# Two graph layers on one core: one gathered tile of 32 fetched as 128 single-row copies, products a block ahead

**Profiler page.** How to read it: one execution, slowest core, us unless ns; L and a number is a source line. 1 busy time by engine, 2 the same in 40 slices (tenths; PEclk the granted TensorE clock), 3 DMA queues, 4 the chain that set the end, 5 groups by cost and what they waited for, 6 DMA issues and landing times.

```text
span 4019.5 us, 59570 instructions
## 1 busy us (share of the span) xinstructions
PE 2862.9 (71%) x15146; PEld 2384.5 (59%) x15147; DVE 1529.4 (38%) x6281; ACT 729.7 (18%) x1357; POOL 2998.7 (75%) x3227
## 2 busy tenths in 40 slices
PE   4656565666555655666578888887888888888787
PEld 3434443444444444444368877777777877888777
DVE  4333333333333333333443343333333333343333
ACT  3111111111111111111331111121112112211211
POOL 7777777777777777777567777777777777777776
PEclk9777767776777677777656667777777677666776
DMA  3222222222222222222232222222222222222221
GB/s 76 54 55 56 55 54 55 56 55 54 55 57 54 55 54 57 54 56 54 74 83 53 50 50 54 50 50 52 51 51 50 52 52 50 50 52 52 52 52 41
DMA packets 178094, 219.83 MB, mean 55 GB/s; under 512 B 61707, under 2 KB 127508, under 8 KB 178076
## 3 DMA queue, kind: packets, MB, share of 16 engines
q0 software_dynamic: 100352, 154.34, 19.1%
q1 hardware_dynamic: 77724, 65.27, 5.7%
HBM read 209.77 MB, written 9.60 MB: 55 GB/s over the span
## 4 chain that ended last, share of the span: by engine, by line
POOL 70%; issue 25%; PE 1%; DVE 1%; DMA 1%; POOLq 1%; ACT 1%; DVEq 0%; ACTq 0%; SPq 0%
POOL g L500 70%; DMA g<-in_x_dram,idx 1%; PE bank L609 1%; ACT shared L794 0%; POOLq L498 0%; POOLq L493 0%; PE bank L701 0%; POOLq L496 0%; DVE g L977 0%; ACT g L771 0%; DMA g<-x_rows,idx 0%; DMA shared<-in_src_dram 0%; DVE lnmv L1039 0%; ACT shared_f L807 0%; DVE reach L841 0%
## 5 line engine op out<-in xcount | busy, mean ns | idle before, releaser
L500 POOL DMA_INDIRECT g<-x_rows,idx x1568 | 1482.4, 945 | 480.8 <-issue 478.9
L500 POOL DMA_INDIRECT g<-in_x_dram,idx x1568 | 1482.1, 945 | 478.7 <-issue 475.6
L609 PE MATMUL bank<-onehot,g 128*96 128x96 f32 x6272 | 985.3, 324 | 1077.8 <-ACT g L771 766.2
L609 PEld LDWEIGHTS bank<-onehot,g 128*96 128x96 f32 x6272 | 867.9, 228 | 1245.3 <-ACT g L771 863.3
L977 DVE TENSOR_TENSOR g<-bank,g 128x384 f32<-128x384 f32 x784 | 432.0, 553 | 1342.9 <-DMA g<-in_x_dram,idx 621.1
L952 DVE TENSOR_SCALAR onehot<-iota_row,rel 128x96 f32<-128x96 f32 x3136 | 624.1, 291 | 14.1
L598 PE MATMUL bank<-V_s,hT 97*128 97x96 f32 x3136 | 549.1, 349 | 7.7
L590 PE MATMUL bank<-eaT,V_pad 68*96 68x128 f32 x3136 | 549.6, 350 | 0.5 <-ACT eaT L726 0.5
L598 PEld LDWEIGHTS bank<-V_s,hT 97*128 97x128 f32 x3136 | 530.6, 263 | 28.1 <-issue 27.9
L581 PE MATMUL bank<-We_diag,eaT 128*128 128x384 f32 x784 | 520.0, 762 | 0.0
L590 PEld LDWEIGHTS bank<-eaT,V_pad 68*96 68x96 f32 x3136 | 518.6, 226 | 1.1 <-ACT eaT L726 1.0
(11 more groups left out here) (95 smaller groups left out, 850.2 us busy)
## 6 DMA issues: line engine op xcount, KB each, us to landing
g<-in_x_dram,idx POOLq DMA_INDIRECT x1568
ea<-in_edge_attr_dram SPq DMA_DIRECT2D x196, 128.0 KB
g<-x_rows,idx POOLq DMA_INDIRECT x1568
ea<-in_edge_attr_dram SPq DMA_DIRECT2D x196, 68.0 KB
shared<-in_x_dram SPq DMA_DIRECT2D x25, 187.5 KB
ck_rows<-in_x_dram SPq DMA_DIRECT2D x25, 168.0 KB
x_rows<-shared_f SPq DMA_DIRECT2D x25, 168.0 KB
ck_rows<-x_rows SPq DMA_DIRECT2D x25, 168.0 KB
```

Of the source, the lines that this page charges most:

```text
L500: nc.gpsimd.indirect_dma_start(out=g[:, u, j * D:(j + 1) * D], out_offset=None, in_=table[:, :], in_offset=bass.IndirectOffsetOnAxis(ap=id ...
L609: last = nc.tensor.matmul(ps_agg[0:D, 0:WINDOW], g[:, u, j * D:(j + 1) * D], of[:, j, :], start=(j == 0), stop=(j == TILES - 1))
```

**Old kernel.**

| what | value |
|---|---|
| time (median of 3) | 4,021.58 us |
| span of the profiled execution | 4,019.5 us |
| GpSimd (POOL) busy | 2,998.7 us, 75%, 3,227 instructions |
| TensorE (PE) busy | 2,862.9 us, 71%, 15,146 matmuls |
| VectorE (DVE) busy | 1,529.4 us, 38%, 6,281 instructions |
| ScalarE (ACT) busy | 729.7 us, 18%, 1,357 instructions |
| chain that ended last | POOL 70% of the span, issue 25%, each of the others 1% or less |
| DMA queues, share of 16 engines' time | software 19.1%, hardware 5.7% |

**Reference program.**

```python
# layer 0: edge_attr is edge_attr_32 [200000, 32]
msg  = relu(x[src] + edge_attr @ We + be)
aggr = segment_sum(msg, dst, num_segments=12500)
h = relu((x + aggr) @ W1 + b1) @ W2 + b2
h = relu((h - mean(h, 0)) * rsqrt(var(h, 0) + 1e-5) * gamma + beta)
x = layernorm(x + h)
# layer 1: edge_attr is edge_attr_17 [200000, 17]
h   = relu(edge_attr @ W1.T + b1)
msg = (h @ W2.T + b2) * x[src]
agg = segment_sum(msg, dst, num_segments=12500)
x = layernorm(x + relu(x @ Ws.T + bs + agg @ Wn.T + bn))
```

**Change tried.** The last tile (j = 7) of the third block (u = 2) of each round is no longer gathered by GpSimd. It lands in a buffer of its own, `gx`, by 128 copies of one row of 384 bytes: 72 are issued from the sync queue in parts of 16, 20, 20 and 16, and 56 from ScalarE's in parts of 20, 20 and 16. Their byte offsets are computed once (index times 384, by VectorE), brought into one row in SBUF by two copies, and loaded into registers by part. A queue begins on the rows of a round when the join of the round before has read `gx`, which has one buffer. The join of that half block becomes two operations. Besides, TensorE runs the first product a block further ahead of the aggregation (in layer 1 each of the two products has a place of its own), the aggregation's addition on VectorE is put behind the join of the next block, with two buffers for the one-hot matrix, and that matrix is built by one operation over eight tiles instead of eight.

```diff
+    ROW_U = RING // 2
+    ROW_J = TILES - 1
+    ROW_BYTES = D * 4
+    SP_PARTS = (16, 20, 20, 16)
+    ACT_PARTS = (20, 20, 16)
...
-        aggB = sb("aggB", [D, N + WINDOW])
+        spare = sb("spare", [P, N + WINDOW])
+        aggB = spare[0:D, :]
+        row_tbl = spare[D:D + 1, 0:ROUNDS * P].bitcast(i32)
...
-        onehot = sb("onehot", [P, TILES, WINDOW])
+        onehot = sb("onehot", [P, 2, TILES, WINDOW])
+        gx = sb("gx", [P, D])
+        gx_bytes = gx[:, :].bitcast(u8)
...
+        class SingleRows:
+            def issue(self, table, layer, r, part):
+                if part == 0 and not (isinstance(r, int) and layer * ROUNDS + r == 0):
+                    self.eng.wait_ge(gx_free, r + layer * ROUNDS)
+                    self.eng.sem_inc(self.waited, 1)
+                before, count = self.first + sum(self.parts[:part]), self.parts[part]
+                self.issued += 1
+                at = [self.eng.alloc_register(f"{self.name}_row{self.issued}_{n}") for n in range(count)]
+                self.eng.load(at, row_tbl[0:1, ds(r * P + before, count)])
+                for k in range(count):
+                    self.eng.dma_start(gx_bytes[before + k:before + k + 1, :], table[:, ds(self.eng.snap(at[k], True, min_val=0, max_val=(N - 1) * ROW_BYTES), ROW_BYTES)]
+                                       ).then_inc(self.landed[part], 16)
...
# sync, in each round
                         load_edges(EA_LAST if last else t * (RING * P) + u * P, u, t * RING + (u + layer * BLOCKS))
+                        if u < RING - 1 and not (isinstance(t, int) and t == 0):
+                            single.issue(table_bytes, layer, t - 1, u + 1)
...
                     if layer:
                         store_if_behind()
+                    single.issue(table_bytes, layer, t, 0)
...
# GpSimd
-                        for j in range(TILES):
+                        for j in range(TILES - (u == ROW_U)):
...
# TensorE: features1 split in hidden (first product) and features1 (second)
-            edges(0, F0, features0, lambda s, h: pe.wait_ge(msg_ready, s * 2 + (RING + h + 1)))
+            edges(0, F0, (features0,), lambda s, h: pe.wait_ge(msg_ready, s * 2 + (RING + h + 1)))
...
+                        for n in range(1, ahead + 2):
+                            stage_of(t, u, n)
                         aggregate(u, s, *rounds.reach(u), messages_ready)
-
-                        if not (final and u == RING - 1):
-                            features(t * RING + (u + 1), (u + 1) % RING, s + 1)
-                        if not (final and u >= RING - 2):
-                            turn_edges((u + 2) % RING, s + 2, t + (layer * ROUNDS + (u + 2) // RING), F)
...
-            edges(1, F1, features1, lambda s, h: pe.wait_ge(joined, s * 2 + (RING + h + 1)))
+            edges(1, F1, (hidden, features1), lambda s, h: pe.wait_ge(joined, s * 2 + (RING + h + 1)))
...
# ScalarE, in each round (ahead is 1 in layer 0, 3 in layer 1)
+                        v = u + ahead
+                        if not (final and v >= RING):
+                            turned(t * RING + v, v % RING, t * RING + (v + layer * BLOCKS))
+                        v = u + ahead - 1
+                        if not (final and v >= RING):
+                            post(t * RING + v, v % RING, t * RING + (v + layer * BLOCKS))
+                        if u == ROW_U and not final:
+                            single.issue(table, layer, t + 1, 0)
+                        if u == ROW_U + 1 and not final:
+                            single.issue(table, layer, t + 1, 1)
+                        if u == 0:
+                            single.issue(table, layer, t, 2)
...
# VectorE
+                    for m, nb in ((0, BLK_A), (1, BLK_B)):
+                        nc.vector.tensor_scalar(row_src[0:nb, m, :], raw[m].rearrange("b (p j) -> b p j", j=TILES)[:, :, ROW_J],
+                                                ROW_BYTES, None, ALU.mult).then_inc(row_src_cast, 1)
...
+                def join(t, u, s):
+                    for h in range(2):
+                        half = g[:, u, h * HALF * D:(h + 1) * HALF * D]
+                        tiles = HALF - (u == ROW_U and h == 1)
+                        dve.wait_ge(feat_made, s * 2 + (RING + h + 1))
+                        dve.wait_ge(rows_in[u][h], t * (16 * tiles) + (layer * ROUNDS + 1) * (16 * tiles))
+                        if tiles < HALF:
+                            most = tiles * D
+                            for landed, parts in ((gx_in_sp, SP_PARTS), (gx_in_act, ACT_PARTS)):
+                                for n, count in enumerate(parts):
+                                    dve.wait_ge(landed[n], t * (16 * count) + (layer * ROUNDS + 1) * (16 * count))
+                            nc.vector.tensor_tensor(half[:, most:], ps_feat[h][:, most:HALF * D], gx[:, :], op).then_inc(gx_free, 1)
+                            nc.vector.tensor_tensor(half[:, 0:most], ps_feat[h][:, 0:most], half[:, 0:most], op).then_inc(joined, 1)
+                        else:
+                            nc.vector.tensor_tensor(half, ps_feat[h][:, 0:HALF * D], half, op).then_inc(joined, 1)
...
# in each block: one-hot of b, join of b, indices of b + RING, then the addition of b - 1
+                        nc.vector.tensor_tensor(onehot[:, u % 2], iota_row[:, :].unsqueeze(1).to_broadcast([P, TILES, WINDOW]),
+                                                rel_of(b).unsqueeze(2).to_broadcast([P, TILES, WINDOW]),
+                                                ALU.is_equal).then_inc(onehot_ready, 1)
+                        join(t, u, s)
+                        nc.vector.tensor_copy(idx[:, u, :], src_all[:, ds((b + RING) * TILES, TILES)]).then_inc(idx_ready, 1)
+                        if before:
...
+                            finish(b - 1, s - 1, lo, hi)
```

More of the change, by code:

```diff
@@ L49, in gnn_two_layers_kernel @@
     i32 = mybir.dt.int32
+    u8 = mybir.dt.uint8
     u32 = mybir.dt.uint32
@@ L71, in gnn_two_layers_kernel @@
     SHARED = (BLOCKS * BLOCK - E) // TILES
+    ROW_U = RING // 2
[3 more added lines that the diff above has]
+    ACT_PARTS = (20, 20, 16)
+    SP_ROWS, ACT_ROWS = sum(SP_PARTS), sum(ACT_PARTS)
+    assert SP_ROWS + ACT_ROWS == P
     EPS = 1e-5
@@ L210, in gnn_two_layers_kernel @@
         dve_waited = sem("dve_waited")
+        sp_waited = sem("sp_waited")
+        act_waited = sem("act_waited")
+        row_src_cast = sem("row_src_cast")
+        row_tbl_in = sem("row_tbl_in")
+        gx_in_sp = [sem(f"gx_in_sp{n}") for n in range(len(SP_PARTS))]
+        gx_in_act = [sem(f"gx_in_act{n}") for n in range(len(ACT_PARTS))]
+        gx_free = sem("gx_free")
         ea_in = [sem(f"ea_in{n}") for n in range(RING)]
@@ L335, in next_far, with __init__, bytes_of @@
                 return self.eng.snap(self.far, min_val=1)
+        class SingleRows:
+            def __init__(self, eng, name, first, parts, landed, waited):
+                self.eng, self.name, self.first, self.parts, self.landed, self.waited = eng, name, first, parts, landed, waited
+                self.issued = 0
+            def issue(self, table, layer, r, part):
[9 more added lines that the diff above has]
+                                       ).then_inc(self.landed[part], 16)
+        def bytes_of(table):
+            return table.rearrange("(o n) d -> o (n d)", o=1).bitcast(u8)
         def chunk_cols(c):
@@ L366, in _ @@
                              a[E - BLOCK:E].rearrange("(b e) -> b e", e=BLOCK)).then_inc(idx_rows_in[2 * n + 1], 16)
+            for m in range(2):
+                nb = len(range(ROW_U, BLK_B if m else BLK_A, RING))
+                r0 = m * (BLK_A // RING)
+                sp.wait_ge(row_src_cast, m + 1)
+                sp.dma_start(row_tbl[0:1, r0 * P:(r0 + nb) * P].rearrange("o (b e) -> o b e", e=P),
+                             row_src[ROW_U:BLK_B if m else BLK_A:RING, m, :]).then_inc(row_tbl_in, 16)
             sp.wait_ge(pads_set, 2)
@@ L382, in _ @@
             loaded = sp.alloc_register("sp_loaded")
+            single = SingleRows(sp, "sp", 0, SP_PARTS, gx_in_sp, sp_waited)
             def edges(layer, F, table):
+                table_bytes = bytes_of(table)
                 rounds.start_layer()
@@ L429, in edges @@
                 one_round(ROUNDS - 1)
+                for part in range(1, len(SP_PARTS)):
+                    single.issue(table_bytes, layer, ROUNDS - 1, part)
                 if layer:
@@ L592, in features1 @@
                     last.then_inc(h_made, 1)
+            def features1(b, u, s):
                 for h in range(2):
@@ L649, in chunk_last, with edges, stage_of @@
                     last.then_inc(ck_out_made, 1)
-            def edges(layer, F, features, messages_ready):
+            def edges(layer, F, stages, messages_ready):
                 rounds.start_layer()
-                turn_edges(0, layer * BLOCKS, layer * ROUNDS, F)
-                features(0, 0, layer * BLOCKS)
```

(121 more changed lines are left out.)

11 lines of the change are left out of this document (6 added, 5 removed).

**Predicted.** The prediction took GpSimd's gathers to bound both edge loops: 4,021.6 us, less 122.5 for 98 gathers, plus 4 (from 1 to 4) for preparing the table, gives 3,903 us, range 3,890 to 4,020.

**Outcome.** New time over old: 1.0316, so slower.

The changed kernel took 4,144.65 us (median of 4 runs, 4,143.08 to 4,161.91) against 4,021.55 us before: a ratio of 1.0316, 95% interval 1.0298 to 1.0334. The forecast was 3,903 us with a range to 4,020, so the direction was wrong. The profiled execution's span was 4,142.8 us, 123.3 more than before.

The account below looks back on a forecast made before the run.

Parts of the forecast that it names:

- That GpSimd bounds the loops, and that a gather less in each of the 98 rounds saves 1.25 us: Both edge loops: a gather costs 1.25 us; one fewer in each of 98 rounds saves 122.5 us, all on the path.
- The sum for the sync queue: Sync queue, each round: 72 copies at 0.40 us, four edge loads, about 2.5 us landing and join: 33 us, under 38.75.
- The way to the other side: Sync queue: at 0.53 us a row copy, its chain takes 42.8 us a round, time about 4,290 us; slower: chance 0.24.
- That the single comparison for eight tiles brings nothing by itself: One-hot matrix on VectorE: one comparison for eight tiles shortens a chain that already has slack, so gains nothing by itself.
- That the products a block ahead bring nothing: TensorE's products: running them ahead shortens a chain that already has slack, so gains nothing by itself.
- TensorE: Second layer: TensorE busy 8.3 us of a 10.0 us block at clock 0.71, still fitting the new 9.7 us.

**Why the prediction was wrong.**

**The main cause.** The sync queue, which issues 72 of the 128 row copies in each round, has another duty in layer 1: to store the finished chunk, 25 times. The change put the first copies of a round behind that store in the queue. The queue worked through its list in order. So it waited until the chunk had been normalised, typically 14.8 us after the buffer for the copies was free, and then until the store had landed and the next registers were loaded, about 4 us more. Only then did the copies begin (19.3 us after the join in the pair of rounds that was read, against 3.1 us in a round without a store). From the start of the store to the next join it was 35.7 us. Rounds with a store therefore took about 50.2 us and rounds without one 35.4 us, 85.6 us for two, where GpSimd alone needs 77.5 us. Moving the store behind the round's copies, with nothing else changed, brought the time from 1.0316 of the time before to 0.9858, that is 184 us. Moving only the chunk's square root ahead of some copies on ScalarE made the store about 2 or 5 us earlier in 16 of 24 rounds, and the next join still followed the store by 35.7 us. The cause is shown by both runs.

**That GpSimd bounds the loops, and that a gather less in each of the 98 rounds saves 1.25 us.** Right. In layer 0, which stores nothing, the joins of the copied rows were 38.85 us apart, where a round of GpSimd had taken 40.0 us. With both faults of the new kernel taken away (the store behind the copies, the comparison in eight parts) it took 3,914.29 us, 11 us from the forecast of 3,903. Of the 122.5 us that the prediction took off, 107 us were there to be had. The changed kernel ended 242 us above the forecast, so it lost them and as much again.

**The sum for the sync queue.** This is the step that failed. The prediction added 72 copies, four edge loads and the landing to 33 us a round, compared that with the 38.75 us of a round, and put the queue's wait for the chunk that it stores at nothing. As a sum of work it came near: without a store the measured chain is 35.4 us from join to join. That is in part luck, since two errors nearly cancel: a copy took 0.33 us instead of the estimated 0.40, and about 2 us in front of each of the four parts had been left out. But it was a sum of busy times for a queue that also waits. The diff shows the conditional store directly in front of the first part, and the trace of the kernel before already had its wait (who waited for whom: us in total, times, longest):

```profile
SPq L391 <- PE bank L571: 2926.0, 351, 13.3
SPq L354 <- DVE ck_yn L940: 441.8, 25, 44.4
```

That was 17.7 us on average for each of the 25 chunks. It cost nothing there, because nothing urgent stood behind it: the queue waited for TensorE for 2,926 us besides, 30 us a round, and GpSimd's own idle time was almost all issue. In the changed kernel the same wait lasted 15.3 us on average, again 25 times, but now ahead of work that a join waits for. With 35.4 of 38.75 us used, 3.4 us were left for any wait.

**The way to the other side.** The prediction named the sync queue as the danger, by a price of 0.53 us for a copy (the rows show 0.52) and with a time of 4,290 us. The queue was the right one, the mechanism was not: the copies were cheap (0.33 us), and what bound was their place behind a wait. A dearer copy would have slowed every round of both layers, while in fact layer 0 ran nearly as forecast, 38.85 us a round against 38.75.

**That the single comparison for eight tiles brings nothing by itself.** Wrong: it costs. VectorE's time for the comparison of a block did fall, from 1.59 to 0.96 us, on an engine with slack; but GpSimd, the bound, paid. With the reordering alone, no rows copied, the kernel took 4,095.41 us (ratio 1.0172) because a gather took 968 ns instead of 945; 3,136 times 23 ns is 72 us. With eight comparisons in it the gather took 947 ns and the ratio was 1.0013. The Trainium skill, page "GPSIMD Engine Reference", section "8. Key points", says that GpSimd shares its SBUF interfaces with VectorE and that instructions of VectorE with two SBUF inputs contend with it. It names a second kind too, instructions in a 2-port perf mode. The trace agrees for the wide comparison, which reads two tensors in SBUF: gathers beside it took up to 1.73 us. But the second input is not all of it. Each of the eight narrow comparisons reads only one tensor, with a scalar per partition, and gathers were held beside these too. As one of them is over after 0.29 us, it could add only some 0.09 us to a gather: a quarter of the gathers of the kernel before (771 of 3,136) ran beside one, and none of them took over 1.05 us. Whether the narrow comparisons run in such a mode, no trace shows. In the changed kernel this fault cost 15 us in layer 0 but is hidden in the whole: with it taken away alone the ratio was 1.0320, no better. With the store moved it is worth 1.25% (0.9858 to 0.9733).

**That the products a block ahead bring nothing.** Right: with them and the later addition, but without row copies and with eight comparisons, the ratio was 1.0013. Whether the copies would hold the pipeline more without them was not tried.

**TensorE.** It was said to fit into the shorter blocks at the granted clock of before, 0.71 of full speed. In the kernel with both faults removed it did, with joins 38.8 us apart; the clock granted there was 0.75.

**What to carry to other kernels.**

Before work is put on an idle queue, write down its whole order of waits and not only its busy time: each wait in front of the new work is now part of the new work's chain, and the test is chain plus wait against the round. A wait that belongs to a later result (here a store) goes behind the work that someone needs next. And when an instruction on an engine with slack is made wider, look at the mean of the instructions on the engine that bounds: here 23 ns on 3,136 gathers was all that told of it.

**What the runs showed of the hardware.**

- A copy of one 384-byte row, with its source offset in a register, occupies the sync or the ScalarE queue for 0.32 to 0.33 us (20 in 6.3 to 6.5 us), though both queues issue at the same time. That is as fast as the static copy before, which was followed by the next after 0.33 us.
- A GpSimd gather that starts while VectorE runs the wide comparison is held until that ends. In the kernel with the reordering alone, each gather that began at least 0.05 us after the comparison and at least 0.13 us before its end (151 in the trace) ended 0.81 to 0.82 us after the comparison did, whatever the overlap, and so took up to 1.73 us instead of 0.94. Of the 346 that began less than 0.05 us after the comparison, or ahead of it, 332 took 1.02 us or less: who comes first seems to go first.
- The narrow comparisons (128x96, one tensor input) hold a gather in the same way, only not for long. In the kernel before and in the one with the reordering and eight comparisons, all 225 gathers that began 0.15 to 0.21 us before the end of one (0.05 us or more after its start) ended 0.81 to 0.82 us after it, and the longest took 1.03 us.
- Length alone does not hold a gather. Beside VectorE's operations that read one of their two inputs from PSUM none was held in these two kernels: 102 gathers that began inside a join of 0.55 us, and 32 that began inside an addition of 1.03 to 1.06 us (`ck_in`), took at most 0.95 us. One of the latter, from the kernel before:

```profile
184.09 1.03 DVE L904 TENSOR_TENSOR ck_in<-bank,aggA 96x500 f32<-96x500 f32 x1 [0.61 <-PE bank L626]
184.42 0.94 POOL L500 DMA_INDIRECT g<-in_x_dram,idx  x1 [0.30 <-issue]
```

By these figures what separates the two ways to build the one-hot matrix is how long a single instruction that holds GpSimd lasts, and not their total: 0.96 us in one piece costs a gather up to 0.8 us, 1.59 us in eight pieces at most 0.09 us.
